# Graph attention on one core: from two passes with a softmax between them to one pass with carried maximum and denominator

### Which function is being tuned?

```python
qkv = x @ W_qkv.T + b_qkv
Q, K, V = jnp.split(qkv, [512, 1024], axis=-1)        # each (n, 8, 64)
scores = jnp.einsum('ehd,ehd->eh', Q[receivers], K[senders]) / sqrt(64)
smax = jax.ops.segment_max(scores, receivers, num_segments=n_nodes)
ex = jnp.exp(scores - smax[receivers])
denom = jax.ops.segment_sum(ex, receivers, num_segments=n_nodes)
att = ex / denom[receivers]
out = jax.ops.segment_sum(att[:, :, None] * V[senders], receivers, num_segments=n_nodes)
out = out.reshape(n_nodes, 512) @ W_ff.T + b_ff
x = _layernorm(x + out)
```

### Which lines change?

E5 and E6 become one pass E5 over the 40 tiles; `soft_max`, `srow`, the stores and loads of the values and three bias additions on VectorE go. A tile's maximum and denominator are scanned along its 128 edges and carry on into the next tile. The weighted mean over a receiver's edges so far is scanned too: each edge has a factor that the sum so far is kept by (`share` 0) and the share of its own value (`share` 1). The kept factors go out to memory and come back broadcast over the partitions. Biases are put into the accumulation banks by ScalarE ahead of each product.

```diff
+    # SyncE
+                def spread_share(step, p=p):
+                    s2 = step.c % 2
+                    wait(sp, shared.done(p, step))
+                    if step.c >= 2:
+                        wait(sp, att_run.free(p, step, 2))
+                    sp.dma_start(X.share[s2], share[:, s2, 0, :]).then_inc(shares_out[s2], 16)
+                    sp.wait_ge(shares_out[s2], 16 * (step.c // 2 + 1) + (0 if step.i is None else 32 * step.i))
+                    by_half = X.share[s2].rearrange("(k h) e -> h k e", h=2)
+                    for half_ in range(2):
+                        sp.dma_start(keep_rows[64 * half_:64 * half_ + 64, s2, :].rearrange("p (k e) -> p k e", k=4),
+                                     by_half[half_].partition_broadcast(64)).then_inc(shares_in[s2], 16)
+                if p == "E5":
+                    unrolled(n, (1, spread_share), (3, store))
...
     # TensorE
-                def qkv(step, p=p):
...
-                    multiply(pM[:, 4, :], xT_hi[:, s2, :], xT_lo[:, s2, :], *weights_at(V_PLACE, DM), 4, DM).then_inc(v_done.sem, 1)
...
-                    multiply(pM[:, s2, :], xT_hi[:, s2, :], xT_lo[:, s2, :], *weights_at(K_PLACE, DM), 4, DM)
-                    multiply(pM[:, 2 + s2, :], rT_hi[:, s2, :], rT_lo[:, s2, :], *weights_at(Q_PLACE, DM), 4, DM).then_inc(product.sem, 1)
+                def value_product(step, p=p):
+                    s2 = step.c % 2
+                    wait(pe, split.done(p, step))
+                    wait(pe, v_set.done(p, step))
+                    multiply(pM[:, 2, :], xT_hi[:, s2, :], xT_lo[:, s2, :], *weights_at(V_PLACE, DM), 4, DM, False)\
+                        .then_inc(v_done.sem, 1)
...
+                def turn_share(step, p=p):
+                    wait(pe, shared.done(p, step))
+                    settle(pe)
+                    nc.tensor.transpose(pM[:, 5, 0:HEADS], share[:, step.c % 2, 1, :], P.ident[0:HEADS, 0:HEADS])\
+                        .then_inc(share_T.sem, 1)
+                def turn_weighed(step, p=p):
+                    wait(pe, weighed.done(p, step))
+                    if step.c >= 1:
+                        wait(pe, att_run.free(p, step, 1))
+                    for k in range(DM // 128):
+                        last = nc.tensor.transpose(pM[:, 4, k * 128:(k + 1) * 128], y[:, step.c % 4, k * 128:(k + 1) * 128], P.ident[:, :])
+                    last.then_inc(att_T.sem, 1)
+                def out_product(step, p=p):
...
+                    wait(pe, att_low.done(p, step))
+                    wait(pe, out_set.done(p, step))
+                    multiply(pM[:, 3, :], aT_hi[:, s2, :], aT_lo[:, s2, :], *weights_at(PLACE[p], DM), 4, DM, False)\
+                        .then_inc(product.sem, 1)
-                    pipelined(pe, n, (0, turn_pair), (1, qkv), (2, turn_scores))
-                elif p == "E6":
-                    pipelined(pe, n, (0, turn_att), (1, turn), (3, dense))
+                    pipelined(pe, n, (2, turn_weighed), (0, turn_pair), (3, out_product), (1, turn_scores),
+                              (0, value_product), (0, key_product), (1, turn_share), (0, query_product))
...
     # ScalarE
+                def exponents(step, p=p):
+                    wait(act, ratio_made.done(p, step))
+                    if step.c >= 1:
+                        wait(act, shared.free(p, step, 1))
+                    nc.scalar.activation(expd[:, :, :], ratio[:, :, :], ACT.Exp, scale=float(DK) ** -0.5).then_inc(exps.sem, 1)
...
+                    pipelined(act, n, (0, take_high_pair), (0, set_query), (3, message_out), (3, set_out_ahead),
+                              (1, exponents), (0, keep_value), (0, set_value_ahead), (2, take_att_high),
+                              (0, keep_key), (0, set_key_ahead))
...
     # VectorE
+                def running_peak(step, p=p):
+                    s2 = step.c % 2
+                    cut = segment_cut[:, bass.ds(step.number(0, 128), 128)]
+                    wait(dve, score_T.done(p, step))
+                    wait(dve, peak_begun.done(p, step))
+                    nc.vector.tensor_tensor_scan(peak[:, s2, 1:129], cut, pM[0:HEADS, 5, 0:128], peak[:, s2, 0:1], ALU.add, ALU.max)\
+                        .then_inc(peak_found.sem, 1)
+                    wait(dve, peak_found.done(p, step))
+                    if step.c >= 1:
+                        wait(dve, exps.free(p, step, 1))
+                    nc.vector.tensor_tensor(ratio[:, 0, :], peak[:, s2, 0:128], cut, ALU.add).then_inc(gap_made.sem, 1)
+                    nc.vector.tensor_tensor(ratio[:, 1, :], pM[0:HEADS, 5, 0:128], peak[:, s2, 1:129], ALU.subtract)
+                    wait(dve, gap_made.done(p, step))
+                    nc.vector.tensor_tensor(ratio[:, 0, :], ratio[:, 0, :], peak[:, s2, 1:129], ALU.subtract).then_inc(ratio_made.sem, 1)
+                def shares(step, p=p):
+                    s2 = step.c % 2
+                    wait(dve, exps.done(p, step))
+                    first = step.c == 0 and step.i is None
+                    nc.vector.tensor_tensor_scan(denom[:, s2, :], expd[:, 0, :], expd[:, 1, :],
+                                                 0.0 if first else denom[:, 1 - s2, 127:128], ALU.mult, ALU.add).then_inc(summed_up.sem, 1)
+                    wait(dve, summed_up.done(p, step))
+                    nc.vector.tensor_tensor(expd[:, 0, :], denom[:, s2, :], expd[:, 1, :], ALU.subtract).then_inc(carried.sem, 1)
+                    nc.vector.reciprocal(ratio[:, 0, :], denom[:, s2, :]).then_inc(inverted.sem, 1)
+                    wait(dve, carried.done(p, step))
+                    wait(dve, inverted.done(p, step))
...
+                    nc.vector.tensor_tensor(share[:, s2, :, :], expd[:, :, :],
+                                            ratio[:, 0, :].unsqueeze(1).broadcast_to([HEADS, 2, 128]), ALU.mult).then_inc(shared.sem, 1)
                 def weigh_values(step, p=p):
                     s = step.c % 4
...
+                    wait(dve, share_T.done(p, step))
+                    wait(dve, v_kept.done(p, step))
...
+                def attention_run(step, p=p):
+                    s2 = step.c % 2
+                    wait(dve, att_T.done(p, step))
+                    dve.wait_ge(shares_in[s2], 32 * (step.c // 2 + 1) + (0 if step.i is None else 64 * step.i))
...
+                        last = nc.vector.tensor_tensor_scan(
+                            scan[:, s2, part], keep_rows[:, s2, part], pM[:, 4, part],
+                            0.0 if step.c == 0 and step.i is None else scan[:, 1 - s2, k * 128 + 127:k * 128 + 128],
+                            ALU.mult, ALU.add)
...
-                def soft_max(dve):
...
-                    pipelined(dve, n, (0, take_low_pair), (1, add_values), (1, add_qk), (1, multiply_qk), (1, score))
-                    soft_max(dve)
-                elif p == "E6":
-                    pipelined(dve, n, (0, weigh_values), (1, run_sums), (2, take_low), (3, message_out))
+                    pipelined(dve, n, (1, multiply_qk), (1, score), (0, take_low_pair), (1, begin_peak), (1, running_peak),
+                              (2, attention_run), (1, shares), (2, take_att_low), (1, weigh_values))
```

More of the change, by code:

```diff
@@ L741 @@
           "E3": S_TILES, "E4": S_TILES, "N5": NODE_STEPS, "E5": D_TILES,
[L742 to L745, removed]
+          "N6": NODE_STEPS, "E7": D_TILES, "N7": NODE_STEPS}
+DENSE = ("N3", "E3", "E4", "N5", "E5", "E7", "N7")
+TRANSPOSED = ("E1", "E2", "N3", "E3", "E4", "N5", "E5", "E7", "N7")
+SCANNED = ("E1", "E2", "E3", "E4", "E7")
 GATHERS = ("N2", "N3", "N6", "N7")
@@ L830, in layers_block @@
         prod = sb("prod", [128, DM])
-        srow = sb("srow", [HEADS, D_TILES * 128])
+        segment_cut = sb("segment_cut", [HEADS, D_TILES * 128], BF16)
+        aT_hi, aT_lo = sb("aT_hi", [128, 2, DM], F32R), sb("aT_lo", [128, 2, DM], F32R)
+        peak = sb("peak", [HEADS, 2, 129])
+        ratio, expd = (res[0:HEADS, 3, at:at + 256].rearrange("p (a n) -> p a n", a=2) for at in (0, 256))
+        denom = sb("denom", [HEADS, 2, 128])
+        share = sb("share", [HEADS, 2, 2, 128])
         scores = sb("scores", [128, 2, HEADS])
-        att = sb("att", [HEADS, 2, 128])
+        values, keep_rows = agg2[:, 0:2, :], agg2[:, 2:4, :]
         z = sb("z", [128, 4])
@@ L864, in layers_block @@
         scanned = Tally(sem("scanned"), SCANNED)
-        scaled = Tally(sem("scaled"), ("E1", "E2", "E3", "E4", "E6"))
+        scaled = Tally(sem("scaled"), ("E1", "E2", "E3", "E4"))
         gated = Tally(sem("gated"), ("E3", "E4"))
@@ L869, in layers_block @@
         product = Tally(sem("product"), TRANSPOSED, credit=2)
-        evacuated = Tally(sem("evacuated"), [p for p in TRANSPOSED if p != "E5"], credit=2)
+        evacuated = Tally(sem("evacuated"), TRANSPOSED, credit=2)
         added = Tally(sem("added"), ("N2",))
@@ L884, in layers_block @@
         score_T = Tally(sem("score_T"), ("E5",))
```

(178 more changed lines are left out.)

32 lines of the change are left out of this document (7 added, 25 removed).

### Where does the old version spend its time?

How to read it: one execution, slowest core, us unless ns; L and a number is a source line. 1 busy time by engine, 2 the same in 40 slices (tenths; PEclk the granted TensorE clock), 3 DMA queues, 4 the chain that set the end, 5 groups by cost and what they waited for, 6 DMA issues and landing times. The chain is left out here.

```text
span 2961.4 us, 47567 instructions
## 1 busy us (share of the span) xinstructions
PE 2262.5 (76%) x11332; PEld 1763.9 (60%) x11332; DVE 1909.3 (64%) x4270; ACT 1190.8 (40%) x2201; POOL 1115.9 (38%) x1259
## 2 busy tenths in 40 slices
PE   5678875306899998969799979999609900599998
PEld 2345543103688886858588868888507700487886
DVE  7348012585677776868566644444689877666887
ACT  0223333304577776646455531111102233335776
POOL 2001113576555544858511132222000077433665
PEclk9798987555899999989899989999859955799999
DMA  7997896676666666868767752222004499656987
GB/s 214 236 248 216 242 277 210 202 215 182 182 203 197 202 195 166 160 126 160 168 231 243 247 177 87 85 85 85 18 21 142 135 348 346 220 163 200 274 268 228
DMA packets 283663, 562.94 MB, mean 190 GB/s; under 512 B 41862, under 2 KB 84490, under 8 KB 275258
## 3 DMA queue, kind: packets, MB, share of 16 engines
q1 hardware_dynamic: 222090, 418.77, 44.9%
q0 software_dynamic: 56832, 137.54, 19.2%
q10 hardware_dynamic: 4656, 5.64, 0.7%
HBM read 395.21 MB, written 193.51 MB: 199 GB/s over the span
## 5 line engine op out<-in xcount | busy, mean ns | idle before, releaser
L1221 PE MATMUL pM<-w_hi,xT_hi 128*128 128x512 f32 (+1 forms) x1766 | 738.7, 418 | 2.6 <-DVE xT_lo L1521 1.9
L1224 PE MATMUL pM<-w_hi,xT_lo 128*128 128x512 f32 (+1 forms) x1766 | 697.0, 395 | 0.0
L1223 PE MATMUL pM<-w_lo,xT_hi 128*128 128x512 f32 (+1 forms) x1766 | 695.7, 394 | 0.0
L1114 POOL DMA_INDIRECT rows<-rows_r,last_D x316 | 342.8, 1085 | 428.6 <-DMA rows_r<-rows 340.1
L1224 PEld LDWEIGHTS pM<-w_hi,xT_lo 128*128 128x128 f32 x1766 | 334.7, 190 | 79.5
L1221 PEld LDWEIGHTS pM<-w_hi,xT_hi 128*128 128x128 f32 x1766 | 335.6, 190 | 63.1 <-DVE xT_lo L1521 4.2
L1223 PEld LDWEIGHTS pM<-w_lo,xT_hi 128*128 128x128 f32 x1766 | 336.8, 191 | 58.0
L1209 PE MATMUL pT<-ident,rows 128*128 128x128 f32 x1112 | 164.5, 278 | 233.7 <-DMA rows<-rows_x,gather_D 189.4
L1184 POOL TENSOR_TENSOR rstd<-ve,half 128x1 f32<-128x1 f32 x316 | 207.9, 658 | 348.1 <-DVE ve L1618 346.1
L1452 ACT ACTIVATE rows<-y,nb,rstd 128x512 f32<-128x512 f32 x316 | 254.4, 806 | 124.8 <-DMA rows_x<-rows 63.2
L1209 PE MATMUL pT<-ident,y 128*128 128x128 f32 x656 | 134.8, 326 | 213.1 <-ACT y L1417 208.9
(11 more groups left out here) (287 smaller groups left out, 4132.9 us busy)
## 6 DMA issues: line engine op xcount, KB each, us to landing
rows<-rows_x SPq DMA_DIRECT2D x316, 256.0 KB, 3.7
bases<-in_L_gnn_basis_dram SPq DMA_DIRECT2D x64, 960.0 KB, 10.4
rows_x<-rows SPq DMA_DIRECT2D x237, 256.0 KB
rows_r<-rows SPq DMA_DIRECT2D x80, 256.0 KB
low_bc<-in_x_dram SPq DMA_DIRECT2D x79, 256.0 KB, 10.8
rows<-in_x_dram SPq DMA_DIRECT2D x79, 256.0 KB, 2.8
rows_a<-rows SPq DMA_DIRECT2D x79, 256.0 KB, 2.7
rows<-rows_a SPq DMA_DIRECT2D x79, 256.0 KB, 2.6
```

The source lines that it names most:

```text
L1114: pool.indirect_dma_start(out=tile[:, ring.slot(p, step), 0:width], out_offset=None, in_=source, in_offset=bass.IndirectOffsetOnAxis(ap=ta ...
L1221: nc.tensor.matmul(dst[:, 0:width], hi[:, at], high_w(k), start=begin and k == 0, stop=False, skip_group_check=not begin)
L1223: nc.tensor.matmul(dst[:, 0:width], hi[:, at], low_w(k), start=False, stop=False, skip_group_check=not begin)
L1224: last = nc.tensor.matmul(dst[:, 0:width], lo[:, at], high_w(k), start=False, stop=k == k_tiles - 1, skip_group_check=not begin)
```

### How long did it take before?

| what | before |
|---|---|
| measured, median of 3 | 2967.53 us (2964.41 to 2972.69) |
| profiled execution, its time and span | 2963.2 us, 2961.4 us |
| TensorE matmul (PE) busy | 2262.5 us, 76% |
| VectorE (DVE) busy | 1909.3 us, 64% |
| ScalarE (ACT) busy | 1190.8 us, 40% |
| GpSimd (POOL) busy | 1115.9 us, 38% |
| mean granted TensorE clock | 0.871 |

### What did the forecast say?

TensorE was taken to bound the pass: 40 tiles of 12.65 us (506) and about 20 of draining make 526 against 609, a gain of 83, with 5 allowed for stalls: 2890 us, 8 times in 10 between 2866 and 2925.

### Did it help?

Run time went down by 2.6%.

The one-pass kernel took 2891.3 us (median of 4, 2886.64 to 2892.49), the kernel before 2967.67 in the same runs. The ratio is 0.9738, 95% interval 0.9721 to 0.9756: 76 us less.

What follows compares the result with a forecast made beforehand.

Steps and rivals of the forecast that it cites:

- The saved trip of the values through memory: In the one pass, value rows were to go through memory no longer; no size of its own was given.
- TensorE's work adds up tile by tile: In each tile, the second pass's TensorE work (3.45 us) adds to the first pass's 9.18: about 12.65 us.
- Stops of TensorE, 5 us allowed: Short stalls of TensorE, since the turn of the shares waits on a long VectorE and ScalarE chain: 5 us.
- Draining, about 20 us: Beyond the 40 tiles' 506 us, three stages that drain one after another: about 20 us, 526 in all.
- The two passes and the softmax, 609 us: The stretch before the change, from about 1754 to the second pass's end near 2363: 609 us.
- 83 us of forecast gain: Over the changed stretch, 609 us before against 526 after: 83 us less, almost the softmax alone.
- The way to the slower side: The carried chain, scores to scan, does not fit a tile and stops TensorE over 2.1 us each; slower: 0.06.
- The forecast's bound of 9 us of VectorE work in a tile: VectorE's work in each tile of the one pass: under 9 us in all, inside the tile's 12.65.
- The estimate in that bound, 3 us for a dozen operations on 8 partitions: VectorE gains a dozen operations on 8 partitions in each tile: an estimated 3 us.

### Why the time came out as forecast, and where two errors cancelled

**What made it faster: shown.** The two passes of before had a softmax of 92.6 us on 8 partitions between them, and TensorE, with no tile to multiply, stood idle there for 93.59 us. With the softmax left out and both passes kept, the stretch from the first row turn to the first gather of the node pass behind fell from 620.5 to 528.3 us, by 92.3: all of it lay open. The one pass brings the stretch to 538.8 us, so it hides the 92.3 and gives 10.6 back, a net of 81.7. The saved trip of the values through memory and the bias additions taken off VectorE show no net gain: the one pass is the slower of the two once neither has to wait for a softmax.

**TensorE's work adds up tile by tile: right.** The forecast added the second pass's TensorE work, about 3.45 us, to the first pass's tile of 9.18, about 12.65 in all; measured 12.75. The 3.45 was put together from single operations; the second pass's own spacing of 3.51 us would have given 12.69. TensorE was busy for 400.00 of 400 us in mid-pass, at the full clock.

**Stops of TensorE, 5 us allowed: not where the forecast put them.** It allowed them since the turn of the shares waits on a long chain over VectorE and ScalarE. That turn waited in none of the first 39 tiles, and 4.93 us in the last, where nothing covers the chain any more; this belongs to draining.

**Draining, about 20 us: mis-sized.** 40 tiles of 12.75 are 510 us, so 538.8 leaves 28.8 for filling and draining, where the forecast counted about 20 for draining alone. At the start TensorE waited three times, 6.2 us in all, for the low halves of the gathered rows. At the end the last tile's shares went through memory for 4.9 us (2272.74 to 2277.64), and TensorE waited 4.93 us for the shares and 2.59 for the low half of the last mean. Before, the same rest was about 620.5 - 92.6 - 40 x 12.69 = 20 us for two fillings and two drains. So the one pass gives back about 8.5 us here, and 40 x 0.06 = 2.4 in the tile: the 10.6, nearly.

**The two passes and the softmax, 609 us: mis-sized.** The forecast placed the first tile at 1754 by counting 40 tiles back from the softmax, and the first row turn was at 1745.25, as the first pass takes some 9 us to fill. It put the end near 2363, and the node pass's first gather came at 2365.78; so the stretch is 620.5 us. Both sides of the difference were thus too short, by 11.5 and by 12.8 us, and 83 us of forecast gain met 81.7.

**The total.** With its 5 us for stops the forecast was 2890 us, and 2891.3 was measured. But the 5 us went elsewhere: in the profiled executions the stretch began 3.9 us later than before, and what follows it took 1.2 us longer. The code ahead of it is unchanged, and over six profiled executions its first row turn came between 1743.49 and 1749.18, and what follows the stretch took 591.5 to 596.8 us; so this is scatter of the other layers, not a cost of the change. A forecast that is right to 1.3 us by such a sum is right by luck to that last part.

**The way to the slower side was near.** The forecast named a chain that does not fit into a tile and stops TensorE for over 2.1 us in each as the danger. With one more reciprocal the chain grew by 1.00 us and a tile by 0.73: the slack was about 0.3 us of 12.75. With three more the kernel took 3035.59 us, slower than before. The forecast's bound of 9 us of VectorE work in a tile was right (8.6 of 12.75) and told little: most of VectorE's idle time lies behind the shares, 2.26 us of it in the wait for the query product. The estimate in that bound, 3 us for a dozen operations on 8 partitions, met 3.49 for nine. With the reciprocal replaced by an operation of 0.21 us, VectorE worked 20.6 us less in 400, and a tile took 12.77 us on the mean, as with the reciprocal: so the chain is hidden as it stands. About 1 us of the chain is no softmax work: the exponentials were ready at 2002.54 and the next operation began at 2003.52, behind another tile's scan. Whether another order of VectorE's operations would give that back as slack was not run.

### What carries over to other kernels?

A stage in which the bounding engine has nothing to do can be worth its whole length (here 92.3 us) once its work rides along with that engine's tiles, even where the carried form costs more work in all; what was given back here, 10.6 us, is mostly the longer filling and draining of a deeper pipeline. Look at the chain between two instructions of the bounding engine, and at what other work stands in it, not at the busy share of the engine that the chain runs on: here a VectorE idle for a third of the time left about 0.3 us of slack. To price a serial stage, leave it out and keep the rest.

### What did the runs show of the hardware that was not expected?

- Short operations carry a fixed cost. A subtraction on 8 partitions took 5.48 us over 5,120 columns and 0.28 over 128, so 40 tiles are 11.2 us. The chain's nine VectorE operations, by the durations of their rows, take 0.13 + 0.47 + 0.28 + 0.27 + 0.27 + 0.45 + 0.28 + 0.93 + 0.41 = 3.49 us a tile, 140 in all, against 88 in the one softmax. The gain came with 1.6 times the softmax time on VectorE, whose total fell only since four bias additions a tile (0.69 us each) went to ScalarE.
- The Trainium skill, "VectorE: DVE Perf Modes", section "The TRN2 errata — SBUF-src ops pay a fixed extra latency per instruction", gives (N+151)/0.96 ns for an f32 tensor_tensor addition of N columns, measured there at 512 and 2,048 columns. An estimate by it for a subtraction of these two widths is 0.29 and 5.49 us; the rows agree, with 0.28 and 5.48.
- A scan over 5,120 columns took 10.81 us, twice the subtraction. By the Trainium skill, "DVE: opcode table, instruction layouts, handler registers and perf-mode slots", section "Datapath and trigger behaviour", the built-in scan runs at half throughput; the trace agrees, with 10.81 us against 5.48.
- TensorE's clock, with three more reciprocals: after a wait of 2.55 us within a tile the next 4.27 us ran at a mean granted clock of 0.68, between its levels of 1.2 and 2.4 GHz, and cost 1.26 us more than at 1.00. In three tiles of the same execution the clock stayed at 1.00 behind waits of 2.40 to 2.56 us, and with waits of 0.46 to 0.67 us in each tile it stayed at 1.00 over 400 us. Why one wait lowers it and another does not was not tried.
